# Cross-attention, latent attention with eight experts, and a ternary feed-forward: value-output products moved, a first group's loads and the maxima spread over queues, 16-bit lookup tables, an early activation-table load

### Which function is being tuned?

```python
def reference(x, ctx_768, ...):                       # x: 2 x 1024 x 256, ctx_768: 2 x 77 x 192
    x = x + _L0_xattn_ref(_layernorm(x), ctx_768, ...)   # 8 heads of 64
    x = x + _L0_ffn_ref(_layernorm(x), ...)              # 16 heads of 8, then 8 experts, top 2
    x = x + _L1_xattn_ref(_layernorm(x), ctx_768, ...)   # 16 heads of 16
    x = x + _L1_ffn_ref(_layernorm(x), ...)              # quantized linear, gelu, layernorm, quantized linear
    return x
# _L0_xattn_ref: softmax(q k^T / 8) v Wo + bo
# _L0_ffn_ref:
    scores = jnp.einsum('bhsk,bhtk->bhst', Q[..., :KPH], K) / math.sqrt(KPH)
    attn = jax.nn.softmax(scores, axis=-1)
    ...
    mla_out = ao @ o_w + o_b
    probs = jax.nn.softmax(mla_out @ router_w + router_b, axis=-1)
    topw, topi = jax.lax.top_k(probs, TOPK)           # 2 of 8
    ...
    h1 = jax.nn.gelu(jnp.einsum('bsd,edf->ebsf', mla_out, w1) + b1[:, None, None, :], approximate=False)
    h2 = jnp.einsum('ebsf,efd->ebsd', h1, w2) + b2[:, None, None, :]
    return hs + 0.3 * jnp.einsum('bse,ebsd->bsd', combine, h2)
# _L1_ffn_ref: act_quant_fake rounds each row to 255 levels of its largest entry, weight_quant_fake to -1, 0, 1
    h = bitlinear(layernorm(x, ln1_g, ln1_b), w1, b1)
    h = layernorm(jax.nn.gelu(h, approximate=False), ln2_g, ln2_b)
    return bitlinear(h, w2, b2)
```

### What was edited?

In turn 0 of the first cross-attention the value-output products and ScalarE's copies of them come ahead of the tile's transposes. Side 1 of group 0 is loaded by GpSimd's queue (three loads of q) and ScalarE's queue (three of k), side 0 by SyncE's; the maxima of side 0 are moved by SyncE, those of side 1 by GpSimd, with a semaphore each. The tables from which the lists are made hold 16-bit numbers on both sides of each comparison, made ready by GpSimd, and their inner axis is now the list and not the number, so that TensorE reads them with a stride. A gelu of one column of constants is executed ahead of the feed-forward's loop.

```diff
                     mm.then_inc(scored, 1)
+                if is_turn(i, 0):
+                    make_U(U_of_turn(i))
                 if live(i):
...
                     mm.then_inc(turned, 1)
-                make_U(U_of_turn(i))
+                if not is_turn(i, 0):
+                    make_U(U_of_turn(i))
                 if live(i - 3):
...
+            def take_U(which):
+                for n in which:
+                    act.wait_ge(prep_pe, 3 + BATCH * KD + n)
+                    rows = U_rows(n % HJT)
+                    act.activation(U[0:rows, n // HJT, n % HJT, :], U_bank(n)[0:rows, 0:DIM],
+                                   ACT.Copy).then_inc(prep_act, 1)
+
             def turn(i, par):
+                if is_turn(i, 0):
+                    take_U(U_of_turn(i))
                 if live(i):
                     t = i
                     act.wait_ge(turned, has(t))
                     act.wait_ge(scored, two_ago(t))
                     act.activation(xT[:, par, :, :].rearrange("p k n -> p (k n)"), ps_x[:, 0:DIM],
                                    ACT.Copy).then_inc(xT_in, 1)
-                for n in U_of_turn(i):
-                    act.wait_ge(prep_pe, 3 + BATCH * KD + n)
-                    rows = U_rows(n % HJT)
-                    act.activation(U[0:rows, n // HJT, n % HJT, :], U_bank(n)[0:rows, 0:DIM],
-                                   ACT.Copy).then_inc(prep_act, 1)
+                if not is_turn(i, 0):
+                    take_U(U_of_turn(i))
                 if live(i - 3):
...
                 to = slice(SIDE * side + at, SIDE * side + at + times * HD)
-                sp.dma_start(self.q[to, g, :, :].rearrange("p c i -> p (c i)"),
-                             qkd[0, 3 - times, side, b, own, :].rearrange("(d c) i -> d (c i)", c=COUPLES).unsqueeze(1)
-                             .to_broadcast([HD, times, COUPLES * SEQ])).then_inc(self.qk_in[g], 16)
-                sp.dma_start(self.k[to, g, :, :].rearrange("p c i -> p (c i)"),
-                             qkd[1, 0:times, side, b, own, :].rearrange("a (d c) i -> d a (c i)", c=COUPLES)
-                             ).then_inc(self.qk_in[g], 16)
+                if "q" in of:
+                    eng.dma_start(self.q[to, g, :, :].rearrange("p c i -> p (c i)"),
+                                  qkd[0, 3 - times, side, b, own, :].rearrange("(d c) i -> d (c i)", c=COUPLES).unsqueeze(1)
+                                  .to_broadcast([HD, times, COUPLES * SEQ])).then_inc(landed or self.qk_in[g], 16)
+                if "k" in of:
+                    eng.dma_start(self.k[to, g, :, :].rearrange("p c i -> p (c i)"),
+                                  qkd[1, 0:times, side, b, own, :].rearrange("a (d c) i -> d a (c i)", c=COUPLES)
+                                  ).then_inc(landed or self.qk_in[g], 16)
                 at += times * HD
+
+    def first_chunks_stored(self, eng):
+
+        for n in range(2):
+            eng.wait_ge(self.stored[n], self.all_stored // 2)
...
+    def move_maxima(eng, s, side):
+
+        eng.wait_ge(step_read, turn_step(s) + 1)
+        for c in range(COUPLES):
+            n = (side * COUPLES + c) * PARTS * 4
+            eng.dma_start(q[SIDE * side + MAXROW:SIDE * side + FULL, s // 2, c, half_of(s)],
+                          mT[n:n + PARTS * 4, s % 2, :]).then_inc((m_in, m_far)[side][s % 2], 16)
+
     def sync(sp):
-        def maxima(s):
-            sp.wait_ge(step_read, turn_step(s) + 1)
-            for side in range(SIDES):
-                for c in range(COUPLES):
-                    n = (side * COUPLES + c) * PARTS * 4
-                    sp.dma_start(q[SIDE * side + MAXROW:SIDE * side + FULL, s // 2, c, half_of(s)],
-                                 mT[n:n + PARTS * 4, s % 2, :]).then_inc(m_in[s % 2], 16)
-
         T.store(sp, 0)
         T.store(sp, 1)
-        for n in range(2):
-            sp.wait_ge(B.stored[n], B.all_stored // 2)
-        B.load(sp, qkd, 0)
+        B.first_chunks_stored(sp)
+        B.load(sp, qkd, 0, (0,))
         B.load(sp, qkd, 1)
         T.store(sp, 2)
         T.store(sp, 3)
         for s in range(STAGES):
-            maxima(s)
+            move_maxima(sp, s, 0)
             if s >= 2:
...
             if i % (2 * ITEMS) == 0:
-                pe.wait_ge(qk_in[g], 16 * B.qk_loads)
+                pe.wait_ge(qk_in[g], 16 * (B.qk_loads - (3 if g == 0 else 0)))
+            if i == 0:
+                pe.wait_ge(B.first_far, 16 * 3)
             since(pe, item_read, i - 1)
...
             if w == c == 0:
-                pe.wait_ge(m_in[s % 2], 16 * SIDES * COUPLES * (s // 2 + 1))
+                pe.wait_ge(m_in[s % 2], 16 * COUPLES * (s // 2 + 1))
+                pe.wait_ge(m_far[s % 2], 16 * COUPLES * (s // 2 + 1))
             since(pe, step_read, step(s, w, SIDES * c + SIDES - 1) - BANKS + 1)
...
             T.add_rows(pool, c)
+        B.first_chunks_stored(pool)
+        B.load(pool, qkd, 0, (1,), "q", B.first_far)
         pool.tensor_copy(identb[:, :], ident[:, :]).then_inc(identb_in, 1)
         values(0)
         maxima(0)
+        move_maxima(pool, 0, 1)
         values(1)
         for s in range(1, STAGES):
             maxima(s)
+            move_maxima(pool, s, 1)
             if s % 2 and s // 2 + 2 < GROUPS:
...
         T.mid_parts(act, 2)
+        B.first_chunks_stored(act)
+        B.load(act, qkd, 0, (1,), "k")
         T.fill(act, 3)
...
     w2_sb, num, mla = rooms.w2, A.num, rooms.mla
-    low = rooms.of_den.bitcast(BF16).rearrange("p (c n) -> p c n", c=LISTS)
-    high = rooms.of_high.bitcast(BF16).rearrange("p (c n s) -> p c n s", c=LISTS, n=2)
+    PART = LISTS // LOW_PARTS
+    low = rooms.of_den.bitcast(BF16).rearrange("p (g n c) -> p g n c", g=LOW_PARTS, c=PART)
+    high = rooms.of_high.bitcast(BF16).rearrange("p (n s c) -> p n s c", n=2, c=LISTS)
+    numbers, tile_numbers = m.sb("numbers", [P, P, PART], BF16), m.sb("tile_numbers", [P, SLOT_TILES, LISTS], BF16)
+    list_no = m.sb("list_no", [P, LISTS], BF16)
...
         pool.memset(ones[:, :], 1.0).then_inc(made, 1)
+        pool.wait_ge(made, 1)
+        pool.tensor_copy(numbers[:, :, :], steps[:, :].unsqueeze(2).to_broadcast([P, P, PART])).then_inc(spread, 1)
+        pool.tensor_copy(tile_numbers[:, :, :], steps[:, 0:SLOT_TILES].unsqueeze(2).to_broadcast([P, SLOT_TILES, LISTS])).then_inc(spread, 1)
+        pool.tensor_copy(list_no[:, :], steps[:, 1:LISTS + 1]).then_inc(spread, 1)
         pool.memset(Q.ones[:, :], 1.0).then_inc(Q.ones_set, 1)
...
                 pe.wait_ge(lows, c // (LISTS // LOW_PARTS) + 1)
-            mm = pe.matmul(ps_g[0][:, 0:2 * SLOT_TILES], low[:, c, :], high[:, c, :, :].rearrange("p n s -> p (n s)"),
+            mm = pe.matmul(ps_g[0][:, 0:2 * SLOT_TILES], low[:, c // PART, :, c % PART], high[:, :, :, c].rearrange("p n s -> p (n s)"),
                            start=c == 0, stop=c == LISTS - 1)
...
         linked(dve.tensor_scalar(tile_no[:, :], tile_no[:, :], ROUND, None, ALU.add))
-        linked(dve.tensor_scalar(tile_no[:, :], tile_no[:, :], ROUND, None, ALU.subtract))
-        linked(dve.scalar_tensor_tensor(out=slot_no[:, :], in0=tile_no[:, :], scalar=-float(P), in1=dest[:, :],
+        linked(dve.tensor_scalar(whole_no[:, :], tile_no[:, :], ROUND, None, ALU.subtract))
+        linked(dve.scalar_tensor_tensor(out=slot_no[:, :], in0=whole_no[:, :], scalar=-float(P), in1=dest[:, :],
                                         op0=ALU.mult, op1=ALU.add))
-        slots = [P, LISTS, SLOT_TILES]
-        linked(dve.tensor_tensor(high[:, :, 1, :], steps[:, 0:SLOT_TILES].unsqueeze(1).to_broadcast(slots),
-                                 tile_no[:, :].unsqueeze(2).to_broadcast(slots), ALU.is_equal))
-        dve.tensor_tensor(high[:, :, 0, :], high[:, :, 1, :], steps[:, 1:LISTS + 1].unsqueeze(2).to_broadcast(slots),
+        slots = [P, SLOT_TILES, LISTS]
+        dve.wait_ge(spread, 3)
+        linked(dve.tensor_tensor(high[:, 1, :, :], tile_numbers[:, :, :], whole_no[:, :].unsqueeze(1).to_broadcast(slots),
+                                 ALU.is_equal))
+        dve.tensor_tensor(high[:, 0, :, :], high[:, 1, :, :], list_no[:, :].unsqueeze(1).to_broadcast(slots),
                           ALU.mult).then_inc(highs, 1)
         dve.wait_ge(highs, 1)
-        dve.tensor_scalar(high[:, :, 1, :], high[:, :, 1, :], own[:, :], None, ALU.mult).then_inc(highs, 1)
+        dve.tensor_scalar(high[:, 1, :, :], high[:, 1, :, :], own[:, :], None, ALU.mult).then_inc(highs, 1)
         for n in range(LOW_PARTS):
-            c = slice(n * LISTS // LOW_PARTS, (n + 1) * LISTS // LOW_PARTS)
-            part = [P, LISTS // LOW_PARTS, P]
-            dve.tensor_tensor(low[:, c, :], steps[:, :].unsqueeze(1).to_broadcast(part),
-                              slot_no[:, c].unsqueeze(2).to_broadcast(part), ALU.is_equal).then_inc(lows, 1)
+            dve.tensor_tensor(low[:, n, :, :], numbers[:, :, :],
```

(18 more changed lines are left out.)

### Where does the old version spend its time?

The page is one execution under the profiler, slowest core; times in us unless marked ns, Lnnn a source line. Parts: engine busy times, 40 slices in busy tenths (PEclk is TensorE's granted clock), DMA queues, the critical chain, the costliest instruction groups (busy, mean ns, idle before and its releaser), DMA issues. The chain is left out here.

```text
span 945.1 us, 18472 instructions
## 1 busy us (share of the span) xinstructions
PE 793.6 (84%) x6437; PEld 463.7 (49%) x6443; DVE 705.8 (75%) x1060; ACT 574.4 (61%) x1227; POOL 272.8 (29%) x382
## 2 busy tenths in 40 slices
PE   6999876599999999999987499999906788768785
PEld 5788743122222222222236499999905666634453
DVE  4578555999999999999787523443219899988896
ACT  1433233089999999999982246444404465568895
POOL 8344261000000000000000345565314445554430
PEclk9999978589999999999997799999955699996788
DMA  8000003210101110114115612222134000000011
GB/s 234 18 0 0 0 18 117 69 31 12 40 24 27 38 31 25 28 45 128 53 57 188 213 57 72 70 70 74 45 130 129 1 1 0 1 1 1 22 34 34
DMA packets 39502, 50.46 MB, mean 53 GB/s; under 512 B 8744, under 2 KB 31272, under 8 KB 39296
## 3 DMA queue, kind: packets, MB, share of 16 engines
q1 hardware_dynamic: 35616, 39.15, 13.9%
q0 software_dynamic: 3744, 10.23, 3.4%
q10 hardware_dynamic: 64, 0.07, 0.0%
HBM read 34.67 MB, written 12.46 MB: 50 GB/s over the span
## 5 line engine op out<-in xcount | busy, mean ns | idle before, releaser
L1041 DVE TENSOR_REDUCE att_mh<-banks 128x2 f32<-128x1024 f32 x256 | 295.4, 1219 | 14.1 <-PE banks L919 13.8
L1123 ACT ACTIVATE arena<-banks 128x512 f32<-128x512 f32 x512 | 277.1, 596 | 28.1 <-PE banks L940 20.1
L958 PE MATMUL banks<-arena 128*32 128x256 f32 x2048 | 163.6, 392 | 6.7 <-ACT arena L1095 6.7
L919 PE MATMUL banks<-arena 48*128 48x512 bf16 x512 | 104.4, 405 | 16.9 <-DVE att_mh L1041 11.8
L940 PE MATMUL banks<-arena 51*128 51x512 bf16 x512 | 101.8, 392 | 9.2 <-ACT arena L1123 7.0
L958 PEld LDWEIGHTS banks<-arena 128*32 128x32 f32 x2048 | 41.2, 108 | 111.4 <-issue 55.2
L1051 POOL CAST att_mp<-att_mf 128x16 bf16<-128x16 f32 x16 | 3.1, 196 | 303.7 <-DVE att_mf L1010 303.7
L940 PEld LDWEIGHTS banks<-arena 51*128 51x128 bf16 x512 | 25.1, 93 | 117.2 <-ACT arena L1123 108.5
L1643 DVE TENSOR_TENSOR arena<-banks,rw_b 128x256 f32<-128x256 f32 x39 | 16.6, 425 | 84.7 <-PE banks L1457 82.0
L1447 PE MATMUL banks<-arena 128*128 128x128 f32 x624 | 77.4, 278 | 1.8 <-ACT arena L1504 1.5
L1447 PEld LDWEIGHTS banks<-arena 128*128 128x128 f32 x624 | 74.0, 194 | 2.5 <-issue 1.7
(11 more groups left out here) (258 smaller groups left out, 1400.8 us busy)
## 6 DMA issues: line engine op xcount, KB each, us to landing
rw_w<-w_dram SPq DMA_DIRECT2D x8, 512.0 KB, 4.3
arena<-w_dram SPq DMA_DIRECT2D x8, 512.0 KB, 7.0
rw_w<-moe_results SPq DMA_DIRECT2D x8, 512.0 KB, 8.0
qk_parts<-rw_w SPq DMA_DIRECT2D x16, 192.0 KB, 2.4
arena<-qk_parts SPq DMA_DIRECT2D x32, 96.0 KB
X<-x_dram SPq DMA_DIRECT2D x4, 512.0 KB, 8.4
arena<-qk_parts SPq DMA_DIRECT2D x32, 64.0 KB
moe_rows<-arena SPq DMA_DIRECT2D x4, 512.0 KB, 3.4
```

The lines of the kernel that those rows point to most:

```text
L919: mm = pe.matmul(ps_m[:, i % 2, side, :], q[rows, g, c, (s % 2) * 512 + t * P:(s % 2) * 512 + (t + 1) * P], k[rows, g, c, half * 512:(half ...
L958: mm = pe.matmul(ps_o[32 * j:32 * (j + 1), at], v[:, s // 2 % SLOTS, w, j, :], e[:, u % E_SLOTS, j, at], start=w == part == 0, stop=w == U ...
L1041: dve.tensor_reduce(mh[:, s % 2, half, :, c, t], ps_m[:, i % 2, :, :], AX.X, ALU.max).then_inc(item_read, 1)
L1123: act.activation(e[:, u % E_SLOTS, j, :], ps_s[:, n % BANKS, :], ACT.Exp).then_inc(step_read, 1)
```

### How long did it take before?

| what | us |
|---|---|
| median of three runs | 946.58 (944.51 to 947.07) |
| profiled execution | 946.91, span 945.1 |
| busy PE / DVE / ACT / POOL | 793.6 / 705.8 / 574.4 / 272.8 |
| first four value-output products, first product to end of last copy | 24.26 to 29.55, of which products to 29.13 |
| last of chunks 0 and 1 stored; VectorE done with the rest of chunk 3 | 149.6; 156.25 |
| four moves of maxima issued for the first stage | 183.87 to 187.46 |
| TensorE idle before the score products until a move of maxima, all 16 stages | 9.9 in 18 times |
| last of the routed rows' stores issued; indices of the gather made | 523.6; 530.46 |
| first gelu product made; first gelu begun | 840.98; 843.08 |

### What was predicted before the run?

The prediction priced four hand-overs by whether the engine waiting there sets the pace of what follows. Its terms, 2 + 3.3 + 1.7 + 3 + 1.1 = 11.1 us off 946.6, gave 935.5 us, between 929 and 941.

### What happened to the run time?

Change in run time: -0.37%.

The changed kernel took 942.75 us as the median of six runs (941.47 to 944.22), against 946.66 us for the kernel before in as many runs beside it (944.51 to 947.07). The ratio is 0.9963, with a 95% interval of 0.9952 to 0.9975: about 3.5 us faster, between 2.4 and 4.5 (the two medians alone differ by 3.9). Each ratio further down is to the kernel before as timed beside that run, with medians of 945.45 to 946.66 us. The forecast was 935.5 us, between 929 and 941.

A forecast was written before the change was run, and what follows sets the result against it.

The forecast's parts named there:

- the start: First cross-attention: value-output products fill TensorE's 3.38 us idle before the first row transposes, which slip about 1.5 us; 2 us.
- the loads over three queues: Attention: group 0's loads, six, three and three on three queues, arrive when VectorE finishes the split; of 3.69 us idle, 3.3 us.
- the maxima over two: Attention: two moves of maxima per queue give about 0.7 us at the first scores, perhaps 1 over fifteen later stages; 1.7 us.
- the 16-bit tables: Tables: packed 16-bit operands shorten the chain about 3.5 us before the first gathers; strided TensorE reads may cost some; 3 us.
- the early gelu: Feed-forward loop: the 1.28 us table load moves ahead into a gap, and ScalarE paces that loop; 1.1 us.
- The rival: Attention: GpSimd's moves and loads land later, 0.8 us per sixteen stages, half the other gains lost; near 950 us, slower 0.04.

### Why the kernel became faster, and by a third of what was forecast

The forecast was 11.1 us, in five terms: 2 for the start, 3.3 for the loads over three queues, 1.7 for the maxima over two, 3 for the 16-bit tables, 1.1 for the early gelu. Measured were 3.5 us. The direction was right, and only the first term had its size.

**The main cause of the measured outcome.** What made the kernel faster is the start: with the value-output products ahead of the first rows and nothing else changed, the kernel took 0.9977 of the time before, 2.2 us (0.9 to 3.4). What kept it from more is in two halves. The two spreads over queues together brought 1.2 us (the kernel without them 0.9976, with them 0.9963) where 5.0 were counted; of the 3.8 us between, 2.85 are GpSimd's drain at the end of the block, which its 35 additional DMAs made 10.50 us in place of 7.65, with every engine waiting. Tables and gelu, counted with 4.1 us, brought nothing that the times show: the kernel with start, tables and gelu took 0.9976, that with the start alone 0.9977.

**The start, 2 us: right in size, short in mechanism.** The forecast was that the four products fill TensorE's idle of 3.38 us. They do, but in the trace the first scores came 3.8 us earlier, since the idle had also cost the clock: behind it the granted clock in the stretch from 22 to 28 us was 0.72, with part of the work at 1.2 GHz in place of 2.4, and without the idle it was 1.00; four products of 128x256 took 1.05 us in place of 1.91. The transposes didn't slip by about 1.5 us, as was forecast, but by 0.2 (24.01 and 24.21). About 0.7 us of the lead was lost again at the second layer's projections: 16 products there took 8.87 us in place of 8.01, since a stretch of low clock covered more of them. With the start alone the scores came 4.1 us earlier and the time fell by 2.2; that the forecast's 2 us fit is in part luck, as it had neither the clock's gain nor what is lost on the way.

**The maxima over two queues, 1.7 us: wrong in sign by the times, and the step that failed.** The forecast took the moves' issue time (3.59 us for four) for the only price, and gave a DMA that GpSimd issues none. The gain that it counted is there in part: TensorE's waits before the score products, 9.9 us in all before, were 6.8 us in the changed kernel (where the profile names no releaser for them), and from VectorE's first maximum to the last exponential it was 334.4 to 335.5 us in the three traces with side 1's maxima moved by GpSimd and 335.7 to 338.3 us in the seven with all of them moved by SyncE, 1.0 us between the medians. The price was not in the attention but behind it, in the drain, and it is larger. With all loads on SyncE, the kernel with side 1's maxima moved by GpSimd took 1.0002 of the time before (0.9987 to 1.0017), and the one with SyncE alone 0.9976 (0.9965 to 0.9986), 2.5 us less; their drains were 10.255 and 7.650 us, 2.6 us apart. With the loads on three queues SyncE alone was better by 1.1 us (0.9951 against 0.9963), in intervals that overlap. That the drain grew, by as much in every such trace, is shown; that the step as a whole costs time rests on the times, for in the traces of the pair with all loads on SyncE the longer drain only took back a lead of 2.4 us, and the spans are 940.9 and 941.1 us. The drain was in the trace of before, as an idle of 7.82 us of GpSimd, from 692 to 700 us, with every other engine waiting for it:

```profile
699.86 0.10 POOL L1885 MEMSET xa_minus_half<- 128x2 f32 x1 [7.82 <-POOLq L55]
```

The forecast had not asked what this wait is made of. The drain in it was 7.65, 7.89, 10.26 and 10.50 us with 78, 81, 110 and 113 DMAs of GpSimd in the block, 81 ns more for each, and 1.33 us in an earlier block with none. The data had landed 5.0 us before it ended in the kernel before and 7.9 us in the changed one, so the wait isn't for them.

**The loads over three queues, 3.3 us: the right place, mis-sized.** The change alone measured 1.1 us (-0.2 to 2.5); taken back from the changed kernel it cost 3.7, put beside the start, tables and gelu with the maxima on SyncE it brought 2.4 (0.9976 to 0.9951). The forecast expected all loads there when VectorE was ready, which takes its idle of 3.69 us before the first maximum nearly away; it still idled 2.38 us in the changed kernel and 1.57 with the loads alone. In the traces two things stand against the forecast. First, though the last load's issue ended 5.0 us earlier, TensorE's first product with these loads came 3.8 to 4.4 us behind it in place of 2.2 to 2.4: in the 8 us behind the first load the DMA engines were busy with a share of 0.44 in place of 0.29, GpSimd's three landed 3.2 to 4.4 us after their issue, and ScalarE spent 2.78 us on issuing its own. So from the first load's issue to VectorE's first maximum it was 8.2 to 9.1 us in the five traces with three queues and 10.4 to 10.6 in the six with one: a gain of 1.3 to 2.4 us. Second, where the start was changed too, the first load was issued 1.0 to 2.8 us later, at 147.1 to 148.6 us with three queues against 145.8 to 146.1 with one. Of that 0.8 to 1.4 us lie in SyncE's eight stores ahead of the loads, 9.59 us in the changed kernel and 8.74 in the one with both spreads undone; the loads wait for these stores. This takes the gain back in the traces, where the first maximum came at 156.1 to 157.7 us with three queues and at 156.2 to 156.6 with one, and the cause of the slower stores is open. So is why the times of the same step differ between 1.1 and 3.7 us in the three pairings; their intervals are 2 to 3 us wide.

**The tables, 3 us: VectorE's part right, TensorE's left out.** The forecast said that strided reads by TensorE may cost some, and gave that 0.5 us. VectorE's chain did lose 3.5 us: 1.46 to 0.81 us, 1.47 to 0.81, 4.62 to 2.49. The Trainium skill's page "VectorE: DVE Perf Modes" (The perf-mode tier table) has two-operand operations at double rate with 16-bit operands in SBUF and at single rate with fp32, and the trace agrees: 1.46 / 0.81 is 1.8. But TensorE's 32 products, whose stationary operand now steps by 8 numbers (16 bytes) and whose moving one by 32 (64 bytes), take 142 ns each where they took 58 (at a granted clock of 1.00) to 88 (at 0.50), so VectorE waits 2.92 us for the list in place of 0.80, and 1.3 us is left between the count and the indices. "SBUF — State Buffer" (Door 1: The DMA port swizzle) of the Trainium skill says that SBUF is read in lines of 16 bytes and that an access which steps on to a new line pays a penalty. The 142 ns agree with it. The clock doesn't explain them: it was 1.00 from 526 to 529 us in the kernel with the tables alone, in the middle of these products. Which of the two operands' steps costs the time isn't shown, as both changed together. Alone the tables were worth 0.6 us (-0.8 to 1.9).

**The early gelu, 1.1 us: off the path.** The forecast held ScalarE for the engine that paces the feed-forward loop. Alone the early gelu measured 1.0006 (0.9993 to 1.0018). From the end of GpSimd's drain to the first gelu the changed kernel gained 1.3 us and lost them by the sixth gelu (lead 2.6, 3.9, 2.5 us). VectorE's norm waits 1.37 us for GpSimd's root there, 1.36 before, and later 2.55 us in both kernels; this chain didn't move by the load.

**The rival, that GpSimd's moves land late and cost each stage 0.8 us**, is not what happened: from the 33rd to the last exponential the lead rose, from 3.1 to 3.7 us. It does happen when all four moves are GpSimd's: that kernel took 949.02 us, with the last exponential 4.8 us later than in the changed kernel and TensorE waiting 8.0 us for moves, though its drain was only 8.14 us.

The parts measured alone, 2.2 for the start, 1.1 for the loads, 0.6 for the tables and -0.6 for the gelu, add up to 3.3 us; the whole change gave 3.5. The moves of maxima are not in this sum, as they weren't measured alone. With the 1.1 or 2.5 us that they cost beside the other parts it would be 2.2 or 0.8 us, so the agreement of 3.3 and 3.5 is luck, within intervals of 2 to 3 us for each part.

### What carries over to other kernels?

Before giving DMAs to GpSimd, look in the trace for the wait of all engines at the end of its block, and count what each DMA adds there (81 ns here, up to 113 of them): a move that saves less than that on the path is a loss. A layout that speeds one engine is priced only when the reads of the next engine are priced too, here 142 ns a product against 58 to 88. A gain at the first item of a loop counts only if it is still there at a later one: the first gelu gained 1.3 us on the drain's end, and the sixth had none of it.

### What did the runs show of the hardware that was not expected?

- GpSimd's DRAIN at the end of a block grew with the DMAs it had issued in it: 1.33, 7.65, 7.89, 10.26 and 10.50 us for 0, 78, 81, 110 and 113. At 145 it was 8.14 us, so the rise isn't a law; what makes it fall was not found. The missing time isn't in GpSimd's scatters, which took 42.7 us in all in that trace and 40.5 to 43.2 us in the others. At the end of another block without DMAs of GpSimd it was 0.67 us.
- TensorE's clock fell behind 3.38 us of idle: 0.72 granted between 22 and 28 us, 1.00 when the idle was filled with four products.
- With the start changed and side 1's loads on other queues, one store's issue by SyncE, ahead of any of these loads, took 1.48 to 2.05 us in four traces; in every trace with the start unchanged or the loads on SyncE each of these stores took 0.58 to 0.72. The cause is open.
- The first of group 0's loads, which wait for the stores to land, was issued 1.8 us after the last store's issue ended in most traces, 2.49 us in the changed kernel's and 3.52 in that of the tables alone. This moves everything behind by as much, and is part of why single traces of one kernel differ by a microsecond.
